# Three PSUM banks in turns for the maxima, shifts and heads of a four-layer attention kernel, and an earlier place for some products

### What does this kernel compute?

```python
x = x + L0_xattn(layernorm(x), ctx, mask)     # small: 16 heads x 8, key mask
x = x + L0_ffn(layernorm(x))                  # 8 experts
x = x + L1_xattn(layernorm(x), ctx)           # wide: 16 heads x 64
x = x + L1_ffn(layernorm(x))                  # "switch" heads
x = x + L2_xattn(layernorm(x), ctx, ctx)      # small
x = x + L2_ffn(layernorm(x))                  # 16 experts
x = x + L3_xattn(layernorm(x), ctx, ctx, full_mask)   # small, mask of 100 x 1444
x = x + L3_ffn(layernorm(x))                  # 8 experts

# in each attention, for each of the 16 heads:
scores = q @ k.T * scale + bias
attn = softmax(scores)
out = attn @ v
```

### Which lines change?

Bank 5 joins banks 2 and 3 in the small layers. A function, `tenants`, walks through the steps and gives each product for the maxima, each shift and each group's heads the next of the three banks in turn, and notes who held that bank before, so that TensorE waits for that reader. Steps of wide slots (and the first small slot behind them) keep the old places. ScalarE copies each group's heads out of PSUM into a buffer in SBUF, from which VectorE reads them. In the steps of small layers where the values' products are issued (c of 2, 6 and 10) the product for the maxima is issued ahead of them.

```diff
+def tenants():
+    place, turn, last = {}, 0, {}
+
+    def put(key, b):
+        place[key] = b, last.get(b)
+        last[b] = key
+
+    for t in range(SLOTS + 1):
+        two = t < SLOTS and (layer(t) == 1 or t == 2 * B)
+        turn = 0 if two else turn
+        for n in range(STEPS):
+            g = n // CT
+            if n % CT == 2:
+                other = ("shift", t - 1, GROUPS - 1) if g == 0 else ("shift", t, g - 1)
+            elif n % CT == CT - 1:
+                other = ("heads", t - 1, 2 + g) if g < 2 else ("heads", t, g - 2)
+            else:
+                other = None
+            if other and 0 <= other[1] < SLOTS and layer(other[1]) != 1:
...
+                put(other, 5 if two else (2, 3, 5)[turn % 3])
+                turn += 1
+            if t < SLOTS:
+                put(("max", t, n), 2 + n % 2 if two else (2, 3, 5)[turn % 3])
+                turn += 1
+    return place
...
+        heads_in = qt_odd[0:T, 1280:1280 + H * VW]
...
             def max_scores(t, n):
...
-                if (t, n) >= (0, 2):
-                    pe.wait_ge(*seen("max_chunk", t - (n < 2), (n - 2) % STEPS))
-
-                dst = bank[2 + n % 2][:, 0:CH]
+                at, held = TENANTS["max", t, n]
+                if held:
+                    pe.wait_ge(*read(held))
+
+                dst = bank[at][:, 0:CH]
...
             def heads_out(s, g):
...
                 pe.wait_ge(*seen("o_copied", s, g))
+                at, held = TENANTS["heads", s, g]
+                if held:
+                    pe.wait_ge(*read(held))
                 for i in range(GH):
-                    h = GH * g + i
-                    mm = pe.matmul(bank[5][0:T, h * VW:(h + 1) * VW], Osb[:, i * T:(i + 1) * T],
+                    mm = pe.matmul(bank[at][0:T, i * VW:(i + 1) * VW], Osb[:, i * T:(i + 1) * T],
                                    picks[:, i, :], start=True, stop=True, skip_group_check=True)
...
                 if c == 10 and 0 <= ns < SLOTS:
                     shift_T(ns, ng)
+
+                mt, mn = divmod(j + AHEAD, STEPS)
+                first = c in (2, 6, 10) and 0 < s < SLOTS and mt < SLOTS and 1 not in (layer(s), layer(s - 1), layer(mt))
+                if first:
+                    max_scores(mt, mn)
                 if 0 <= s < SLOTS and layer(s) != 1 and c in (6, 10):
                     values(s, g, c // 4 - 1)
...
-                if 0 <= j + AHEAD < SLOTS * STEPS:
-                    max_scores(*divmod(j + AHEAD, STEPS))
+                if 0 <= j + AHEAD < SLOTS * STEPS and not first:
+                    max_scores(mt, mn)
                 side.run(j)
...
+            def heads_out(s, g):
+
+                act.wait_ge(*seen("heads", s, g))
+                if g == 0 and s and layer(s - 1) != 1:
+                    act.wait_ge(*seen("heads_taken", s - 1))
+                act.activation(heads_in[:, 36 * g:36 * g + 36], bank[TENANTS["heads", s, g][0]][0:T, 0:GH * VW], ACT.Copy).then_inc(*did("heads_in", s, g))
...
+                if c == 7 and 0 <= ps_ < SLOTS and layer(ps_) != 1:
+                    heads_out(ps_, pg)
...
-                dve.wait_ge(*seen("heads", p, GROUPS - 1))
-                o3 = heads_ps.rearrange("t (h d) -> t h d", h=H)
+                dve.wait_ge(*seen("heads_in", p, GROUPS - 1))
+                o3 = heads_in.rearrange("t (h d) -> t h d", h=H)
```

More of the change, by code:

```diff
@@ L111 @@
 KEYED = [t for t in range(SLOTS) if layer(t) != 1]
+def tenants():
[15 more added lines that the diff above has]
+            if other and 0 <= other[1] < SLOTS and layer(other[1]) != 1:
+                if other in (("shift", 2 * B, 0), ("shift", 2 * B, 1)):
+                    last[5] = "wide", 2 * B - 1, GROUPS - 2 + other[2]
+                put(other, 5 if two else (2, 3, 5)[turn % 3])
[4 more added lines that the diff above has]
+    return place
+TENANTS = tenants()
 def last_values(s):
@@ L377, in build @@
         as_bf16 = [bank[i][:, :].bitcast(BF16) for i in range(8)]
-        heads_ps = bank[5][0:T, 0:H * VW]
         wide_ps, sums_ps = bank[5][:, 0:2 * T], bank[5][:, 2 * T:4 * T]
-        shift_small = as_bf16[5][STACK:ROWS, 400:400 + GW]
+        heads_in = qt_odd[0:T, 1280:1280 + H * VW]
         def unit_ps(*key):
@@ L954, in switch_out, with read @@
                 mm.then_inc(*filled("y1", p))
+            def read(held):
+                return seen({"max": "max_chunk", "shift": "shift", "heads": "heads_in", "wide": "oT"}[held[0]], *held[1:])
             def max_scores(t, n):
@@ L988, in shift_T @@
             def shift_T(t, g):
[L990 to L997, removed]
+                if (t, g) == (B, 1):
+                    pe.wait_ge(*seen("heads_in", B - 1, GROUPS - 1))
+                elif layer(t) == 1 and (t, g) != (B, 0):
+                    pe.wait_ge(*(seen("oT", t, g - 2) if g >= 2 else seen("oT", t - 1, GROUPS - 2 + g)))
                 pe.wait_ge(*seen("maxima", t, g))
@@ L1007, in shift_T @@
                     return
+                at, held = TENANTS["shift", t, g]
+                if held:
+                    pe.wait_ge(*read(held))
                 for n in range(4):
-                    mm = pe.transpose(shift_small[:, n * T:(n + 1) * T], MZ[:, 2 * g + n // 2, n % 2, :], identb[0:T, 0:T])
+                    mm = pe.transpose(as_bf16[at][STACK:ROWS, n * T:(n + 1) * T], MZ[:, 2 * g + n // 2, n % 2, :], identb[0:T, 0:T])
                 mm.then_inc(*did("shift_ps", t, g))
@@ L1259, in prepare @@
                     act.wait_ge(*full("qt", t, 2 * half))
+                    if t == B + 1:
+                        act.wait_ge(*seen("heads_taken", B - 1))
                     if t == B:
@@ L1357, in shift @@
                     return
-                act.activation(QS[t % 2][STACK:ROWS, 2 * g:2 * g + 2, :].rearrange("p a n -> p (a n)"), shift_small, ACT.Copy
-                               ).then_inc(*did("shift", t, g))
+                act.activation(QS[t % 2][STACK:ROWS, 2 * g:2 * g + 2, :].rearrange("p a n -> p (a n)"),
+                               as_bf16[TENANTS["shift", t, g][0]][STACK:ROWS, 0:GW], ACT.Copy).then_inc(*did("shift", t, g))
+            def heads_out(s, g):
[3 more added lines that the diff above has]
+                act.activation(heads_in[:, 36 * g:36 * g + 36], bank[TENANTS["heads", s, g][0]][0:T, 0:GH * VW], ACT.Copy).then_inc(*did("heads_in", s, g))
             def over(s, g):
@@ L1852, in maxima @@
                 dve.wait_ge(*seen("max_scores", t, n))
-                src = bank[2 + n % 2][0:T, 0:CH]
+                src = bank[TENANTS["max", t, n][0]][0:T, 0:CH]
                 if l == 3:
```

### What does the profiler show before the change?

How to read it: one execution, slowest core, us unless ns; L and a number is a source line. 1 busy time by engine, 2 the same in 40 slices (tenths; PEclk the granted TensorE clock), 3 DMA queues, 4 the chain that set the end, 5 groups by cost and what they waited for, 6 DMA issues and landing times.

```text
span 2409.4 us, 47660 instructions
## 1 busy us (share of the span) xinstructions
PE 2240.1 (93%) x17156; PEld 1410.6 (59%) x17156; DVE 1798.4 (75%) x4329; ACT 1216.7 (50%) x2629; POOL 777.4 (32%) x785
## 2 busy tenths in 40 slices
PE   7988899999999999999999898889889999999998
PEld 5566665665655555555555454555555666666666
DVE  5777777786677777777777677777777777777775
ACT  3766666554433333333333345566666655555553
POOL 3111111005466656575756654111111111111000
PEclk8999999999999999999999999999999999999999
DMA  5432222200001101010111223232223322222210
GB/s 147 162 98 70 63 68 70 52 24 36 27 22 49 44 27 44 27 69 24 49 35 36 70 59 117 64 112 76 70 70 91 88 80 77 77 79 78 69 32 3
DMA packets 56278, 154.11 MB, mean 64 GB/s; under 512 B 12732, under 2 KB 18948, under 8 KB 53484
## 3 DMA queue, kind: packets, MB, share of 16 engines
q1 hardware_dynamic: 56044, 151.06, 21.7%
HBM read 123.76 MB, written 27.06 MB: 63 GB/s over the span
## 4 chain that ended last, share of the span: by engine, by line
PE 68%; DVE 19%; issue 6%; ACT 4%; POOL 1%; DMA 0%; DVEq 0%; SPq 0%; ACTq 0%; POOLq 0%
PE bank L1032 10%; PE bank L1083 10%; PE bank L984 7%; PE bank L1060 7%; DVE mxp L1863 6%; PE bank L1039 5%; PE bank L912 4%; PE bank L851 4%; PE bank L982 3%; DVE early L1859 2%; PE bank L731 2%; PE bank L878 2%; PE bank L702 2%; PE bank L1037 2%; PE bank L1071 1%
## 5 line engine op out<-in xcount | busy, mean ns | idle before, releaser
L1863 DVE TENSOR_REDUCE mxp<-bank 100x1 f32<-100x482 f32 x1152 | 745.1, 654 | 272.4 <-PE bank L984 167.4
L1341 ACT ACTIVATE P<-bank 128x400 f32<-128x400 f32 x1224 | 601.3, 505 | 607.8 <-PE bank L1039 554.8
L984 PE MATMUL bank<-KS,qreg 97*128 97x482 bf16 x1152 | 429.3, 373 | 68.0 <-DVE mxp L1863 52.1
L661 POOL TENSOR_TENSOR accP<-accP,P 128x400 f32<-128x400 f32 x352 | 366.6, 1042 | 318.3 <-ACT P L1329 281.4
L1329 ACT ACTIVATE P<-P 128x400 f32<-128x400 f32 x312 | 167.3, 536 | 516.7 <-DVE P L1888 503.9
L1039 PE MATMUL bank<-qreg,KS 128*128 128x200 bf16 x2304 | 390.5, 251 | 8.7 <-ACT qreg L1358 6.3
L1859 DVE CUSTOM_DVE_ANT_0 early<-bank,early 100x482 f32<-100x482 f32 x384 | 245.3, 655 | 99.3 <-PE bank L984 92.5
L1083 PE MATMUL bank<-P,vreg 128*128 128x400 f32 x768 | 313.7, 504 | 0.6 <-issue 0.2
L1039 PEld LDWEIGHTS bank<-qreg,KS 128*128 128x128 bf16 x2304 | 218.1, 100 | 158.9 <-issue 30.5
L1060 PE MATMUL bank<-P,vreg 128*32 128x300 f32 (+1 forms) x4608 | 269.0, 341 | 2.9 <-ACT P L1341 0.6
L1888 DVE TENSOR_TENSOR P<-bank,shifts 128x400 f32<-128x400 f32 x288 | 164.7, 572 | 125.4 <-PE bank L1032 123.1
(11 more groups left out here) (256 smaller groups left out, 3412.3 us busy)
## 6 DMA issues: line engine op xcount, KB each, us to landing
KS<-scratch_k SPq DMA_DIRECT2D x288, 90.4 KB
KS<-scratch_odd SPq DMA_DIRECT2D x288, 90.4 KB
ctxT<-in_ctxT SPq DMA_DIRECT2D x31, 768.0 KB, 4.4
scratch_k<-kpreg SPq DMA_DIRECT2D x11, 1084.5 KB, 4.9
scratch_odd<-kpreg SPq DMA_DIRECT2D x11, 1084.5 KB, 4.6
switch_w<-in_swq SPq DMA_DIRECT2D x8, 1280.0 KB, 5.5
switch_w<-in_swv SPq DMA_DIRECT2D x8, 1280.0 KB, 5.7
vreg<-in_ctxN SPq DMA_DIRECT2D x8, 768.0 KB, 4.2
```

Source lines behind the costliest of these rows:

```text
L661: pool.tensor_tensor(dst, dst, src, ALU.add).then_inc(*did("p_added", s, g, c))
L984: mm = pe.matmul(dst, qreg[0:BIAS_ROW + 1, t % 2, own], KS[0:BIAS_ROW + 1, h // 2, cols], start=True, stop=True)
L1341: act.activation(P[0:CW, n, :], bank[c % 2][0:CW, 0:GW], ACT.Exp).then_inc(*did("exp", s, g, c))
L1863: V_.reduce_max(mxp[:, GH * g + i, ch:ch + 1], src, AX).then_inc(*did("max_chunk", t, n))
```

### How long did it take before?

| | |
|---|---|
| time, median of 3 runs | 2415.31 us (2411.16 to 2429.91) |
| profiled execution, time | 2411.16 us |
| profiled execution, span | 2409.4 us |
| mean granted TensorE clock | 0.991 |
| TensorE (PE) busy | 2240.1 us, 93% |
| VectorE (DVE) busy | 1798.4 us, 75% |
| ScalarE (ACT) busy | 1216.7 us, 50% |
| GpSimd (POOL) busy | 777.4 us, 32% |

### What did the forecast say?

TensorE, alternating with VectorE at the maxima's banks, was taken to bound the small layers. Of 60 to 100 us of stall some 45 us come back: 2415 - 45 = 2370 us, 8 in 10 between 2333 and 2410.

### Did it help?

Change in run time: -1.5%.

| | before | after |
|---|---|---|
| time, median | 2414.97 us (2411.16 to 2429.91) | 2380.43 us (2377.13 to 2386.4) |
| ratio | | 0.9848, 95% interval 0.9802 to 0.9895 |
| span of the profiled execution | 2409.4 us | 2376.9 us |
| TensorE busy | 2240.1 us | 2235.5 us |
| TensorE idle (span less busy) | 169.3 us | 141.4 us |

The change makes the kernel 34.5 us faster. In the profiled executions 32.5 us are gone: 27.9 us of TensorE's idle time and 4.6 us of its busy time. The latter can shrink although the products are the same 17156, since busy time is the union of instructions that overlap. All times compared here are of executions at a granted clock of 0.977 or more; one execution of a later kernel (ScalarE's copies alone), at a clock of 0.651, took 3137.58 us and is left out of that kernel's ratio.

What follows compares the result with a forecast made beforehand.

Steps and rivals of the forecast that it cites:

- the path passes between TensorE and VectorE at the maxima's banks: Small layers (0, 2, 3): TensorE sets the pace, but the end is set by a path changing between both engines there.
- 60 to 100 us of stall there: TensorE's stall at the maxima's banks, nearly all in small layers: 61.7 us visible idle time, about 100 us in all.
- The share of 45: Part of the 60 to 100 us of stall in the small layers that the change takes back: some 45 us.
- scaled it by 1.7: Weight load idles 35.5 us against 20.3 us (1600 to 2300 us), so stall may be 1.7 times the visible idle time.
- the rest turns into waits on VectorE's side work: Stall in the small layers beyond the some 45 us taken back becomes waits on VectorE's side work.
- the earlier product helps VectorE: Product for the maxima ahead of the 16 small values' products comes sooner for VectorE in three of twelve steps.
- ScalarE's copies cost below 30 us of its time: 96 small copies, under 0.3 us each, on a half idle engine; off the path except some 0.3 us at the end.
- the strongest case against the forecast: Maxima's products wait for ScalarE's copies behind its exponentials: 0.4 us in 192 turns, 77 us, ending near 2447; slower 0.08.

### Why was the prediction right, and which term was too large?

The measured gain is 34.5 us, and its main cause is the third bank for the small layers' maxima. These are products of TensorE that VectorE reduces from PSUM, and a bank is free for the next one when its reduction is done. With the third bank (and ScalarE's copies) and without the new order the kernel took 2388.79 us against 2416.59 us, ratio 0.9875 (0.9853 to 0.9898), and TensorE's idle time in front of these products fell from 61.7 to 26.2 us. With the copies alone nothing changed (ratio 0.9986, 0.9961 to 1.0011). The earlier place of the product by itself gave a ratio of 0.9933 (0.9913 to 0.9953). All together: 2380.43 us, ratio 0.9848 (0.9802 to 0.9895).

- Forecast: the path passes between TensorE and VectorE at the maxima's banks. Right, and shown from the other side too: with VectorE's reductions halved, the kernels with two and with three banks take the same time, 2338.66 and 2336.95 us. So what the third bank absorbs are waits that VectorE's time causes, as far as two kernels show it in which TensorE is already 95% busy.
- Forecast: 60 to 100 us of stall there, of which 45 us come back, time 2370 us. The share of 45 was a judgement that no row gave. This is the term that was too large: 34.5 us came back. TensorE's visible waits at these products did fall by 42.1 us (61.7 to 19.6), but others grew: those on `hm`, a buffer that VectorE writes for the experts' products, by 8.1 us (5.7 to 13.8), and 6.1 us on VectorE's sequencer appeared in front of the experts' last products, 5.6 of them in layer 2. By the kernel's line 1780 this is the signal that VectorE has scaled `hm`, so it is VectorE's side work too. That leaves 27.9 us, and TensorE's idle time as a whole fell by 27.9 us (169.3 to 141.4). The forecast took the visible wait as the smaller part of the stall and scaled it by 1.7, since the weight load (which overlaps other products) idles longer than the products; what came back was less even than the visible part.
- Forecast: the rest turns into waits on VectorE's side work. Right in kind. Layer 0, the first small one, shows it best. By the first and last starts of products that mark the layers it won 5.8 us where layer 2 won 18.9 us, although its waits at the maxima's banks fell by 17.2 us (19.5 to 2.3). The waits on `hm` rose by 8.1 us there (4.9 to 13.0). Halving the reductions in the kernel before shortened layer 0 by 22.8 us, so VectorE's time is what it lacked. The lines below show one such step.
- Forecast: the earlier product helps VectorE. Right, though it was given no size of its own: alone it gave 14.0 us. A longer wait for the bank was expected of it before that run; the wait became shorter, 61.7 to 48.2 us. What the place adds beside three banks isn't settled: the ratios with and without it are 0.9848 and 0.9875, and their intervals overlap.
- Forecast: ScalarE's copies cost below 30 us of its time and nothing of the kernel's. Right. They take 19.3 us in all, and the strongest case against the forecast (0.4 us in each of 192 turns, 77 us) did not come about.

The waits of TensorE in layer 0 (first 620 us; total us, times, longest), in the kernel before:

```profile
PE bank L984 <- DVE mxp L1863: 19.5, 42, 1.6
PE bank L851 <- DVE hm L1739: 4.9, 11, 0.8
```

And in the kernel after (first 610 us):

```profile
PE bank L887 <- DVE hm L1797: 13.0, 12, 1.6
...
PE bank L1025 <- DVE mxp L1921: 2.3, 7, 0.5
```

One step of layer 0 shows how the wait moves. VectorE ranks the experts there, with comparisons (`cmp`) between the reductions, and TensorE needs the `hm` that stands behind them in VectorE's order. The kernel before, by order of time (start us, duration us; TensorE's idle time and its releaser in brackets):

```profile
341.08 0.65 DVE L1863 TENSOR_REDUCE mxp<-bank 100x1 f32<-100x482 f32 x1
...
341.65 0.83 DVE L1593 TENSOR_TENSOR cmp<-gsc 100x16 f32<-100x16 f32 x1
...
342.69 0.35 DVE L1739 TENSOR_TENSOR hm<-hm,bank 128x200 f32<-128x200 f32 x1
...
343.10 1.14 PE L851 MATMUL bank<-xnT_F,early 128*128 128x100 f32 x8 [0.79 <-DVE hm L1739]
...
348.80 0.38 PE L984 MATMUL bank<-KS,qreg 97*128 97x482 bf16 x1 [0.93 <-DVE mxp L1863]
...
350.22 0.38 PE L984 MATMUL bank<-KS,qreg 97*128 97x482 bf16 x1 [0.87 <-DVE mxp L1863]
350.76 1.90 PE L851 MATMUL bank<-xnT_F,early 128*128 128x100 f32 x8 [0.16 <-DVE hm L1739]
```

The same step after, 1.2 us ahead in time:

```profile
339.87 0.65 DVE L1921 TENSOR_REDUCE mxp<-bank 100x1 f32<-100x482 f32 x1
...
340.44 0.83 DVE L1651 TENSOR_TENSOR cmp<-gsc 100x16 f32<-100x16 f32 x1
...
341.48 0.35 DVE L1797 TENSOR_TENSOR hm<-hm,bank 128x200 f32<-128x200 f32 x1
...
341.89 1.14 PE L887 MATMUL bank<-xnT_F,early 128*128 128x100 f32 x8 [0.80 <-DVE hm L1797]
...
344.17 0.38 PE L1025 MATMUL bank<-KS,qreg 97*128 97x482 bf16 x1 [0.32 <-DVE mxp L1921]
...
349.56 1.14 PE L887 MATMUL bank<-xnT_F,early 128*128 128x100 f32 x8 [1.59 <-DVE hm L1797]
```

The first wait for `hm` stays as it was (0.79 and 0.80 us). From there to the last line TensorE waited 0.93 and 0.87 us at the maxima's banks and 0.16 us for `hm` before, 1.96 us in all. Now it waits 0.32 us at the banks and 1.59 us for `hm`, 1.91 us in all. The stretch between the two waits for `hm` is 7.66 us before (343.10 to 350.76) and 7.67 us after (341.89 to 349.56). So the change moved the wait from the banks to `hm` and won nothing here: VectorE's work up to `hm` sets the time. VectorE is busy for 9.36 of the 10 us from 340 to 350 us before, and for 9.25 after:

```profile
340.00:350.00 10.00, 7.49 (x81) 5.21 (x73) 9.36 (x29) 6.58 (x16) 3.11 (x3) 1.00 0.05 12
```

```profile
340.00:350.00 10.00, 7.23 (x65) 4.75 (x65) 9.25 (x28) 5.47 (x14) 3.11 (x3) 1.00 0.14 37
```

What stays open: what moving or shortening the comparisons would bring was not tried, and why layer 2 wins more than layer 3 from the change (18.9 and 7.1 us) was not isolated.

### What carries over to other kernels?

When two engines pass buffers back and forth and both are busy for three quarters of the time or more (TensorE 93% and VectorE 75% here), a third buffer takes away waits of single late turns, but not those of a stretch in which the reader has hardly a gap. In this case the visible wait at these buffers was more than a third buffer could win (61.7 us of waits, 34.5 us won), so take it as a ceiling and not as a floor. Test the limit by making the other engine's work shorter: here VectorE's reductions, cut to half their columns in the kernel before, shortened it by 77.9 us, more than twice what the whole change gave. A small copy on a half idle engine is a cheap way to free a bank that is held long (here 96 copies, and the ratio with them alone was 0.9986, with 1 inside its interval).

### What did the runs show of the hardware?

A reduction on VectorE that reads every second column of a PSUM bank takes 404 to 406 ns for 241 elements where 482 neighbouring ones take 654 to 655. If the stride costs nothing, that is about 1.04 ns for an element and some 155 ns fixed. VectorE's plain copies of neighbouring columns out of PSUM bear this out: 251 ns for 100 of them and 566 ns for 400 are 1.05 ns for an element and 146 ns fixed. The Trainium skill (VectorE: DVE Perf Modes, section "The TRN2 errata — SBUF-src ops pay a fixed extra latency per instruction") gives VectorE 0.96 GHz, by which one element each cycle would be an estimated 1.04 ns; the trace agrees. The Trainium skill's table in the same section has 120 cycles fixed for a PSUM source, an estimated 125 ns. The trace does not agree: the reductions show some 155 ns, 30 ns more, and the measurement decides.

ScalarE's copy of 100 x 36 from PSUM to SBUF takes 201 ns, against 496 ns for its copy of 3 x 400. Its group in the trace of the kernel after:

```profile
L1415 ACT ACTIVATE qt_odd<-bank 100x36 f32<-100x36 f32 x96 | 19.3, 201 | 10.4 <-PE bank L1113 1.1
```
